# Contraction over 192 channels as 128 + 2 x 64 side by side, one softmax for two time tiles, and their weights set apart by DMA

**Profile.** How to read it: one execution, slowest core, us unless ns; L and a number is a source line. 1 busy time by engine, 2 the same in 40 slices (tenths; PEclk the granted TensorE clock), 3 DMA queues, 4 the chain that set the end, 5 groups by cost and what they waited for, 6 DMA issues and landing times.

```text
span 2146.9 us, 53727 instructions
## 1 busy us (share of the span) xinstructions
PE 1995.1 (93%) x19008; PEld 1629.1 (76%) x19008; DVE 1466.0 (68%) x3240; ACT 1258.9 (59%) x2758; POOL 593.6 (28%) x929
## 2 busy tenths in 40 slices
PE   6798999999999899999989889999999987999997
PEld 3566788888776688888876668888877666788876
DVE  4799866565579966666468986656558984656562
ACT  2555566667555466666655556666655544565653
POOL 4434222222233322222123422222223431222220
PEclk8899999999999999999999999999999989899998
DMA  2110000000020000000002000000002002000100
GB/s 67 37 46 26 16 17 11 7 11 4 9 56 25 23 21 11 8 7 11 5 15 58 25 20 17 11 7 11 4 9 57 22 24 71 8 7 11 40 12 12
DMA packets 54192, 46.28 MB, mean 22 GB/s; under 512 B 6684, under 2 KB 53284, under 8 KB 54056
## 3 DMA queue, kind: packets, MB, share of 16 engines
q1 hardware_dynamic: 53864, 44.47, 7.5%
q0 software_dynamic: 192, 0.02, 0.0%
HBM read 16.16 MB, written 3.15 MB: 9 GB/s over the span
## 4 chain that ended last, share of the span: by engine, by line
PE 63%; issue 16%; DVE 9%; POOL 7%; ACT 4%; DMA 1%; POOLq 0%; DVEq 0%; ACTq 0%; SPq 0%
PE ps L589 14%; PE ps L598 11%; PE ps L575 7%; PE ps L471 6%; PE ps L518 6%; PE ps L450 4%; POOL kbd L1120 4%; PE ps L495 4%; PE ps L528 3%; PE ps L557 3%; PE ps L481 3%; POOL p L1127 2%; DVE ptt L812 2%; DVE mx L773 1%; ACT kbd L941 1%
## 5 line engine op out<-in xcount | busy, mean ns | idle before, releaser
L786 DVE TENSOR_REDUCE sm<-p 128x12 f32<-128x384 f32 (+1 forms) x256 | 192.4, 751 | 398.3 <-ACT p L967 394.4
L589 PE MATMUL ps<-x,w 97*128 97x256 f32 (+1 forms) x1536 | 351.4, 383 | 7.7 <-ACT gt L999 6.0
L589 PEld LDWEIGHTS ps<-x,w 97*128 97x128 f32 (+1 forms) x1536 | 288.7, 191 | 60.1 <-ACT gt L999 9.6
L967 ACT ACTIVATE p<-p 128x384 f32<-128x384 f32 (+1 forms) x256 | 175.2, 684 | 221.8 <-DVE p L778 220.3
L812 DVE STREAM_TRANSPOSE ptt<-p 32x384 f32<-32x384 f32 x512 | 290.8, 568 | 7.0 <-POOL p L1127 1.6
L598 PE MATMUL ps<-w,gt 128*128 128x192 f32 x1536 | 264.5, 329 | 1.3 <-ACT gt L999 0.7
L598 PEld LDWEIGHTS ps<-w,gt 128*128 128x128 f32 x1536 | 248.1, 190 | 6.0 <-ACT gt L999 3.0
L518 PE MATMUL ps<-kbd,q 64*32 64x128 f32 (+1 forms) x4608 | 229.4, 321 | 23.2 <-DVE p L778 18.3
L1120 POOL TENSOR_SCALAR kbd<-k,mask 128x256 f32<-128x256 f32 x512 | 237.8, 483 | 15.0 <-PE ps L518 10.6
L773 DVE TENSOR_REDUCE mx<-ps 128x12 f32<-128x384 f32 (+1 forms) x256 | 191.6, 748 | 45.5 <-PE ps L518 38.3
L778 DVE TENSOR_TENSOR p<-ps,mx 128x384 f32<-128x384 f32 (+1 forms) x256 | 194.0, 758 | 20.3 <-DVE mx L773 0.2
(11 more groups left out here) (90 smaller groups left out, 3318.7 us busy)
## 6 DMA issues: line engine op xcount, KB each, us to landing
stage<-xt_all SPq DMA_DIRECT2D x64, 192.0 KB, 2.6
stage<-ot_all SPq DMA_DIRECT2D x64, 192.0 KB, 2.6
w<-in_L_conv_W SPq DMA_DIRECT2D x8, 576.0 KB
h<-in_x SPq DMA_DIRECT2D x8, 384.0 KB, 6.5
xt_all<-in_x SPq DMA_DIRECT2D x1, 3072.0 KB, 13.4
out<-h SPq DMA_DIRECT2D x16, 192.0 KB, 2.0
wv_t<-in_L_conv_Wv_t SPq DMA_DIRECT2D x4, 144.0 KB, 2.3
wv_s<-in_L_conv_Wv_s SPq DMA_DIRECT2D x4, 144.0 KB
```

The source lines that it names most:

```text
L589: mm = pe.matmul(bank((Y0, Y1)[j % 2], m * GTOK, (m + 1) * GTOK), w1[0:rows, c, (2 * j + m) * P:(2 * j + m + 1) * P], x3[0:rows, c, :], st ...
L786: dve.tensor_reduce(sm[:, :], pr[g.u][t][:, 0:HEADS * seq].rearrange("p (h k) -> p h k", h=HEADS), AX.X, ALU.add).then_inc(sum_done, 1)
L967: act.activation(pr[g.u][t][:, 0:cols], pr[g.u][t][:, 0:cols], ACT.Exp).then_inc(exp_done, 1)
```

**Old kernel.**

- time: 2143.98 us, median of 3 runs (2143.5 to 2147.17)
- profiled execution: 2148.66 us, its span 2146.9 us
- granted TensorE clock, mean of the span: 0.971
- PE busy: 1995.1 us, 93%
- PEld busy (weight loads, beside PE): 1629.1 us, 76%
- DVE busy: 1466.0 us, 68%
- ACT busy: 1258.9 us, 59%
- POOL busy: 593.6 us, 28%
- chain that ended last, by engine: PE 63%, issue 16%, DVE 9%, POOL 7%, ACT 4%
- PE busy from 680 to 730 us, time steps: 43.41 of 50.00 us
- PE busy from 1000 to 1100 us, space steps: 96.04 of 100.00 us
- mean of a weight load, 128 columns, in the MLP (L589): 191 ns
- mean of a weight load, 128 columns, in the turning of the weights (L528): 142 ns

**Task.**

```python
x = x + net(group_norm(x, 32))          # x: (B=2, T=32, L=64, D=192)

def block(h):                           # 4 layers; 12 heads of 16
    y = layer_norm(h, lts, ltb); h = h + attention(y, "time")  @ Wo_t + bo_t
    y = layer_norm(h, lss, lsb); h = h + attention(y, "space") @ Wo_s + bo_s
    y = layer_norm(h, l2s, l2b); h = h + gelu(y @ W1 + b1) @ W2 + b2      # 192 -> 768 -> 192
    return h

def attention(y, mode):                 # q = y Wq, k = y Wk, v = y Wv
    w = softmax(q . k / 4)              # "time": over T for each (b, l); "space": over L for each (b, t)
    return w . v
```

**Change tried.** TensorE contracts the first 128 channels with all its rows and the last 64 with half of them: tile 0 of a group has its tail on rows 64 to 127 and tile 1 on rows 0 to 63, with a copy of the weights' tail on either half. Moving operands are thus 128 columns wide (192 for v) instead of 256. The two time tiles of a group get their scores in one PSUM region of 128 x 768 and one maximum, subtraction, exponential, sum and normalisation. VectorE turns them with one transpose, and four DMAs put the sequences apart. ScalarE no longer spreads the third quad of keys; GpSimd spreads all keys of a group and then normalises the older time group. Weights times v comes a step later, the second MLP product too. The MLP bias moves into the GELU, which is six activations of two tiles instead of three. The loads of the layer's weights are issued by ScalarE, more of them, and loops run over four steps.

```diff
+def tail(t):
+    return slice((GT - 1 - t) * TAIL, (GT - t) * TAIL)
...
+def half(t):
+    return slice(t * QROWS, (t + 1) * QROWS)
...
+        def places(main, tails):
+            return ((0, P, main, slice(0, P)), (P, D, tails, tail(0)), (P, D, tails, tail(1)))
...
         def load_qkv(queue, kind, l, done):
             q, k, v = (f"W{m}_{kind}" for m in "qkv")
-            for dst, name, lo, hi in ((0, q, 0, 128), (128, k, 0, 128), (256, q, 128, D), (320, k, 128, D)):
-                queue.dma_start(wqk[kind][0:CH, :, dst:dst + hi - lo], chunks(name, l, lo, hi)).then_inc(done, 16)
-            queue.dma_start(wv[kind][0:CH, :, :], chunks(v, l)).then_inc(done, 16)
+            for c0, c1, dst, rows in places(wqk[kind], wqk_tail[kind]):
+                for at, name, lo, hi in ((0, q, 0, D), (D, k, P, D), (2 * P, k, 0, P)):
+                    queue.dma_start(dst[rows, at:at + hi - lo], wide(name, l, c0, c1, lo, hi)).then_inc(done, 16)
+            for c0, c1, dst, rows in places(wv[kind], wv_tail[kind]):
+                queue.dma_start(dst[rows, :], wide(v, l, c0, c1)).then_inc(done, 16)
...
+                tokens = xt_all[:, :, bass.ds(g.n * GTOK, GTOK)]
+                sp.dma_start(stage[g.u][:, 0:GTOK], tokens[:, 0, :]).then_inc(s_stage[g.u], 16)
+                for t in range(GT):
+                    sp.dma_start(stage[g.u][tail(t), GTOK:GTOK + P], tokens[tail(0), 1, t * P:(t + 1) * P])\
+                      .then_inc(s_stage[g.u], 16)
...
+            def set_apart(g):
...
+                sp.wait_ge(ptc_done, g.N + 1)
...
+                    sp.wait_ge(av_mm, g.tile(0))
...
+                for s in range(TSEQ):
+                    rows = slice(s * T, (s + 1) * T)
+                    sp.dma_start(ptt[rows, s, :], pr[g.u][1][rows, :]).then_inc(s_ptt, 16)
...
+            def step(s):
+                if s.next and s.next.kind == "t":
+                    stage_time(s.next)
+                if s.old_t:
+                    set_apart(s.old)
+                if s.coming:
+                    stage_space(s.coming)
...
+                for t in range(GT):
+                    pe.transpose(bank(dst, t * P, (t + 1) * P), normal(k, g)[:, t, 0:P], ident[:, :])
+                for t in range(GT):
+                    at = t * D + (TAIL if k == "t" or t == 0 else P)
+                    mm = pe.transpose(bank(dst, GTOK + t * P, GTOK + (t + 1) * P), flat(k, g)[:, at:at + P],
+                                      ident[:, :])
+                mm.then_inc(tr_mm[k], 1)
...
-            def qkv(g, part):
...
-                        for c in range(2):
-                            mm = pe.matmul(bank(X1, j * GTOK, (j + 1) * GTOK), wqk[kind][0:CH, c, j * P:(j + 1) * P],
-                                           src[0:CH, c, :], start=(c == 0), stop=(c == 1))
...
+                for m in range(3):
                     for t in range(GT):
...
+                        pe.matmul(bank(X0 + t, m * P, (m + 1) * P), wqk[g.kind][:, m * P:(m + 1) * P],
+                                  source(g)[:, t * P:(t + 1) * P], start=(m == 0), stop=False, skip_group_check=True)
...
+            def qk_tail(g):
+                for m in range(3):
+                    for t in range(GT):
+                        mm = pe.matmul(bank(X0 + t, m * P, (m + 1) * P), wqk_tail[g.kind][tail(t), m * P:(m + 1) * P],
+                                       source(g)[tail(t), GTOK:GTOK + P], start=False, stop=True,
+                                       skip_group_check=True)
+                mm.then_inc(qk_mm, 1)
...
+            def v_main(g, fresh):
+                if not g.apart:
+                    pe.wait_ge(qk_cp, g.att + 1)
+                for t in range(GT):
+                    pe.matmul(v_bank(g, t), source(g)[:, t * P:(t + 1) * P], wv[g.kind][:, :], start=fresh, stop=False,
+                              skip_group_check=True)
+            def v_tail(g):
+                for t in range(GT):
+                    mm = pe.matmul(v_bank(g, t), source(g)[tail(t), GTOK:GTOK + P], wv_tail[g.kind][tail(t), :],
+                                   start=False, stop=True, skip_group_check=True)
+                mm.then_inc(v_mm, 1)
...
+                for pair in (((0, 0), (0, 1)), ((1, 0), (1, 1)), ((0, 2), (1, 2))):
+                    for s in range(TSEQ):
+                        for t, j in pair:
+                            mm = score(g, t, j, s, T, S_TIME + block_at(t, j) * (QUAD * T))
+                mm.then_inc(s_mm, 2)
...
+                pe.wait_ge(s_ptt, (g.N + 1) * (16 * TSEQ))
+                for t in range(GT):
+                    for c in range(2):
+                        for e in range(2):
+                            for j in range(3):
+                                p = 3 * c + j
+                                o = ps[32 * j:32 * j + 32, (O0 + t) * BANK + c * P:(O0 + t) * BANK + (c + 1) * P]
+                                at = block_at(t, p // 2) * P + (2 * (p % 2) + e) * T
+                                mm = pe.matmul(o.rearrange("p (s q) -> p s q", s=TSEQ), vt[g.w][:, t, p, e, :],
+                                               ptt[:, :, at:at + T], start=(e == 0), stop=(e == 1))
...
+                for m in range(MT):
...
+                    for t in range(GT):
+                        pe.matmul(hidden(m, t), w1[:, m * P:(m + 1) * P], x3[:, t * P:(t + 1) * P],
+                                  start=m in (0, 4), stop=False, skip_group_check=True)
...
+            def mlp_tail(g, blocks):
+                for m in blocks:
+                    for t in range(GT):
+                        mm = pe.matmul(hidden(m, t), w1_tail[tail(t), m * P:(m + 1) * P], x3[tail(t), GTOK:GTOK + P],
+                                       start=False, stop=True, skip_group_check=True)
                 mm.then_inc(w1_mm, 1)
...
+            def max_sub(g, t, inc):
+                heads, seq = weights_of(g, t)
+                at = S_TIME if g.kind == "t" else S0 * BANK + t * (QUAD * L)
+                sc = ps[:, at:at + heads * seq].rearrange("p (h k) -> p h k", h=heads)
+                n = g.tile(t) + inc
+                dve.wait_ge(s_mm, n)
+                dve.tensor_reduce(mx[:, 0:heads], sc, AX.X, ALU.max).then_inc(max_done, inc)
...
-            def turn_time(g, t):
-                dve.wait_ge(pn_t, g.own(t) + 1)
-                if g.opening and g.c == 0:
-                    dve.wait_ge(s_const, 2)
-                else:
-                    dve.wait_ge(av_mm, g.tile(t) - 1)
-                for s in range(TSEQ):
-                    sl = slice(s * T, (s + 1) * T)
-                    ins = dve.transpose(ptt[t][sl, :, sl], pr[g.u][t][sl, 0:HEADS * T].rearrange("p (h k) -> p h k", h=HEADS))
-                ins.then_inc(ptt_done, 1)
+            def turn_time(g):
+                dve.wait_ge(pn_t, g.N + 1)
+                if g.c >= 2:
+                    dve.wait_ge(s_ptt, (g.N - 1) * (16 * TSEQ))
+                dve.transpose(pr[g.u][1][:, :], pr[g.u][0][:, :]).then_inc(ptc_done, 1)
...
-            def qk8_copy(g):
-                act.wait_ge(qk8_mm, g.att + 1)
-                if not g.opening:
+            def qk_copy(g):
+                act.wait_ge(qk_mm, g.att + 1)
+                if g.has(2):
                     act.wait_ge(s_mm, (g.att - 1) * GT)
-                act.wait_ge(kbd_done, g.att)
-                act.activation(q8[g.u][:, :], bank(X1, 0, GTOK), ACT.Copy, scale=QSCALE)
-                act.copy(k8[:, :], bank(X1, GTOK, 2 * GTOK)).then_inc(qk8_cp, 1)
-            def qk4_copy(g):
-                act.wait_ge(qk4_mm, g.att + 1)
-                act.activation(q4[g.u][64:128, :], bank(X0, 0, GTOK)[0:64, :], ACT.Copy, scale=QSCALE)
-                for j in range(QUAD):
-                    ins = act.activation(kbd4[g.u][64:128, j, :], bank(X0, 0, GTOK)[64:128, :], ACT.Copy,
-                                         scale=mask[64:128, j:j + 1])
-                ins.then_inc(qk4_cp, 1)
+                if g.has(1):
+                    act.wait_ge(kbd_done, g.att)
+                act.copy(k8[:, :].rearrange("p (t n) -> p t n", t=GT), two_banks(X0, 2 * P, 3 * P))
+                for t in range(GT):
+                    act.copy(k4[half(t), :], bank(X0 + t, P, 2 * P)[64:128, :])
+                act.activation(q8[g.u][:, :].rearrange("p (t n) -> p t n", t=GT), two_banks(X0, 0, P), ACT.Copy,
+                               scale=QSCALE)
+                for t in range(GT):
+                    ins = act.activation(q4[g.u][half(t), :], bank(X0 + t, P, 2 * P)[0:64, :], ACT.Copy, scale=QSCALE)
+                ins.then_inc(qk_cp, 1)
...
+                    src = two_banks(Y0, m * P, (m + 1) * P) if m < 4 else two_banks(X0, (m - 2) * P, (m - 1) * P)
+                    ins = act.activation(gt[g.u][:, m, :].rearrange("p (t n) -> p t n", t=GT), src,
+                                         ACT.Gelu_apprx_tanh,
```

(131 more changed lines are left out.)

771 lines of the change are left out of this document (350 added, 421 removed).

**Effect.** Run time went up by 8.6%.

| | before | after |
|---|---|---|
| time, median | 2145.57 us (2143.5 to 2147.42, 4 runs) | 2329.66 us (2328.11 to 2334.68, 4 runs) |
| ratio | | 1.0862, 95% interval 1.0841 to 1.0884 |
| profiled execution, its span | 2148.66, 2146.9 us | 2328.11, 2326.1 us |
| granted TensorE clock, mean | 0.971 | 0.907 |
| PE busy | 1995.1 us, 93% | 1903.2 us, 82% |

What follows compares the result with a forecast made beforehand. TensorE was taken to set the pace, with VectorE also nearly full in time steps. 2144 - 95 (space steps) - 110 (time steps) + 10 (loads and opening) = 1949, rounded to 1945 us; range 1865 to 2060, 8 times in 10.

Steps and rivals of the forecast that it cites:

- The time steps, put at 6.8 us each: Time steps: TensorE about 6 us, GpSimd near 5 us, so 6.8 us for about 8.5; 64 x 1.7 = 110 us saved.
- Fewer columns: MLP's first product: time goes by columns, 2.6 us plus 1.3 us for tails instead of 5.37, saving about 1.3 us.
- The strongest way to the other side: MLP, q, k, v: weight loads neither hide behind 128-column matmuls nor overlap across row halves; 2400 us; slower had chance 0.10.
- half of that cost of the loads: Milder case of weight loads not hiding behind matmuls, with half their cost: about 2200 us for the kernel.
- The gain of the space steps: Space steps: 1.3 us from the MLP and 0.9 us from q, k, v; 64 x 2.2 = 140 us, two thirds expected.
- The 95 us taken off: Space steps: two thirds of 140 us, because each 128-column instruction needs its own weight load.
- The loads on ScalarE: ScalarE's issuing of more weight loads, together with the longer opening, costs 10 us.

**Why the prediction was wrong.**

It forecast 1945 us, range 1865 to 2060, and gave slower a chance of 0.10; the change took 2329.66 us, 8.6% more than before.

**The main cause.** The changed kernel puts the softmax weights of time attention on a longer way: GpSimd spreads the new keys block-diagonally before it normalises the older group's weights, and four DMAs stand between their transpose and the product with v. Together these close a loop through TensorE, ScalarE, GpSimd, VectorE and the DMA queue of 17.8 us for two time steps. With GpSimd normalising first the kernel took 2220.18 us, with the DMAs left out 2220.94 us, with both 2172.22 us: 157 of the 184 us. In that last kernel some stages are faster than before and others slower, so the 157 us is what the two cost, and the 27 us that is left is a balance.

**The time steps, put at 6.8 us each: the step that failed.** A layer has 16 time steps (0 to 15) and 16 space steps (16 to 31). The work of TensorE in a time step was put at about 6 us, GpSimd's at near 5 us, and the sum stood on the fuller engine with a little for the DMA. Measured in steps 6 to 13 was 9.4 us a step (301.2 us for 32), for 8.6 us before. The sizes of the engines' work were right: with normalisation first and no DMAs, TensorE's step was 6.13 us, and with the normalisation first alone it was 7.0 us (224.7 us for 32), close to the 6.8 us forecast for the change itself. What the prediction did not do was to lay the links end to end: q and k 3.1 us, copies 1.8 us, spread 3.2 us, normalisation 1.5 us, transpose 1.0 us, DMAs 4.1 us from the first issue (2.45 us of issuing) to the product, product 1.95 us, and then ask which of them wait for each other in the order of each engine. GpSimd was busy 28% of the time before and 31% after, and its work was counted without its order; putting the normalisation first, and nothing else, took 109 us off. The sum also took 1.7 us off all 64 time steps as if each ran at 8.5 us, but the first three of each layer took 203.2 us for 12 before, 17 us each, and 209.6 us after.

**Steps 14 to 17 of each layer were not looked at.** The prediction knew time steps of 8.5 us and space steps of 22.15 us. In between, where projections and layer norms run without the MLP, four layers went from 198.3 to 331.8 us, 134 us of the loss. There the q and k of a step need the layer norm of the step before. Putting the normalisation first on GpSimd took 47 us of it off, and leaving out the DMAs as well another 15 us. The rest, 72 us (270.0 for 198.3), is open in its cause. Where it lies is seen in the kernel with both: TensorE waits about 3 us for the layer norm and up to 3 us more for ScalarE's copies before the next q and k, which then take 2.90 us where the same twelve take 1.50 us at full clock:

```profile
740.38 0.43 PE L430 MATMUL ps<-ident,xn_s 128*128 128x128 f32 x2 [2.97 <-DVE xn_s L798]
...
744.65 2.90 PE L480 MATMUL ps<-stage,wqk_s 128*128 128x128 f32 x12 [3.09 <-ACT vs L999]
```

Finishing and copying v ahead of the turn of the space rows left the changed kernel at 2327.89 us. On the kernel that normalises first (2220.18 us), the projection moved ahead gave 2243.41 us, and q and k moved behind it 2224.63 us. Each of these orders laid another chain bare: the layer norm, the copy out of a shared PSUM bank, the spread of the keys. That it is the longer spread (3.2 us on GpSimd for 1.84 us, as ScalarE did a part before) together with the shared banks is argued, and was not tried. One rival can be read off: in step 15 of the first three layers ScalarE issues 12 loads for the next layer's time attention (816.34 to 823.43 us in the second), where SyncE issued five in step 19 before. The last layer has no such loads. It takes 79.4 us in steps 14 to 17 where the others take 83.2 to 85.1, and 66.5 us where they take 65.4 to 69.6 with normalisation first and no DMAs, so these loads are a small part.

**The fall of the clock** belongs to this and was not in the sum. In these steps of the second layer the granted clock went from 0.93 to 0.72, and TensorE was busy 14.1 us longer, 14 of the 35 us lost there. Busy time times clock is about the same, 39.5 us before and 40.7 us after, an estimate from these figures: the work did not grow. So a wait cost twice, itself and the slower work behind it, as where q and k took 2.71 us for 1.60 behind a wait of 3.78 us.

**Fewer columns: right in kind, too large in size.** The MLP's first product was put at 2.6 us over 128 channels and 1.3 us for the tails, for 5.37 us. These are its rows after, in the order of main part and two parts of tails, from the timeline:

```profile
1022.19 2.94 PE L640 MATMUL ps<-x,w 128*128 128x128 f32 x24 [0.73 <-ACT x L986]
...
1026.15 1.16 PE L646 MATMUL ps<-x,w_tail 64*128 64x128 f32 x16
...
1027.47 0.61 PE L646 MATMUL ps<-x,w_tail 64*128 64x128 f32 x8
```

The main instructions are (2.94 - 0.29) / 23 = 0.115 us apart, the tails (1.16 - 0.28) / 15 = 0.059 us, half of it (0.29 and 0.28 us are the means of one record). By these distances, an estimate, the 48 take 4.2 us, where 24 of 256 columns, 0.217 us apart, took 5.2 us: 1.0 us less, for the 1.3 us taken. The strongest way to the other side, that weight loads would not hide behind 128-column matmuls, did not come about. The Trainium skill, "TensorE: Matmul & The Clock Gate", section "LDWEIGHTS (loading the stationary operand)", puts a load at its columns over 1.2 and independent of its rows, 107 ns for 128 columns; an estimate by that page alone, loads one after another, would make the 24 tails 2.6 us. The trace has 1.77 us for their matmuls and 1.55 us for their loads, so the loads on the two halves of the rows overlap, which is what that page's "The mechanism" says of different row groups. The prediction's figure for half of that cost of the loads, about 2200 us, was added up wrongly: 2144 + 160 - 60 is 2244.

**The gain of the space steps: much of it given back in waits.** TensorE's busy time in steps 18 to 31, the full space steps, of the second layer fell by 23.2 us, 1.66 us a step, where 2.2 us was the sum and 1.5 us was taken. Its idle time rose by 18.3 us: in the whole kernel the turn for the MLP waited 36.3 us for VectorE's layer norm (11.7 us before), and the MLP itself 49.6 us for ScalarE's scaled copy (before, TensorE stood idle for 7.7 us in all ahead of that product). The 95 us taken off came out as 46 us. The first three layers gained 5 to 8 us each in these steps. The last gained 27 us, 19 us of it in a single step that took 39.7 us before and 21.0 us after, and that has nothing to do with columns. Before, VectorE waited there for the load of the input for the last residual:

```profile
1810.77 1.59 SPq L381 DMA_DIRECT2D xt_all<-in_x  x1
...
1824.17 0.56 DVE L821 TENSOR_TENSOR h<-h,xt_all 128x384 f32<-128x384 f32 x1 [18.96 <-DMA xt_all<-in_x]
```

SyncE issued it behind other loads; in the changed kernel ScalarE issues it at 1943.02 us, 47 us before that step begins. Without it, about 27 us are left for the narrower columns.

**The loads on ScalarE: too small.** 10 us was set for them and the opening, which grew by 2.3 us (to the first maximum). With the loads for space attention, projections and MLP left out of the layers the kernel took 2303.62 us, 26 us less, and the steps in which they stand (3 to 5 of each layer, 160.8 us for 104.3 before) 37 us less; the other 19 us there stay open. A load costs its issuer 0.3 to 1 us here, 13.5 us from the first to the last of the 21 of a layer, and that engine copies q and k for everybody.

**What to carry to other kernels.**

Before a change to a kernel whose engines work in order over several groups at a time, follow one group through every engine from its input to the point where it frees a buffer, with each engine's order of work as a link, and compare that loop's length with the step; busy shares do not show it. An engine that is idle 70% of the time, as GpSimd here, can set the pace by what it does first: work that is ready belongs ahead of work that still waits for another engine. A DMA between two engines is a link of its issue and its landing, 4.1 us for four of them here; a step of slack for it would be the remedy to try, and no run here has tried it.

**What the runs showed of the hardware that was not expected.**

Matmuls in float32 of 128 rows and 128 columns with a weight load of 128 columns for each kept 0.115 us a pair at full clock. With 256 columns for a load of the same size it was 0.217 us a pair, so the time goes nearly by the columns that move, and the loads, 206 ns long by their records, overlap with the matmuls of the same rows. Behind a wait of 2.62 us the same 24 took 4.57 us for 2.94 us; the granted clock was 0.50 from 1175.0 to 1177.0 us, the lower level of 1.2 GHz, and 1.00 in the other row:

```profile
1151.48 2.94 PE L640 MATMUL ps<-x,w 128*128 128x128 f32 x24 [0.60 <-ACT x L986]
...
1174.49 4.57 PE L640 MATMUL ps<-x,w 128*128 128x128 f32 x24 [2.62 <-ACT x L986]
```

One transpose of 128 x 768 on VectorE took 0.98 us, less than two of the 32 x 384 ones of before at 0.568 us each, for eight of which it stands.
